# Third pass of a four-layer graph kernel: fp16 mixer, accumulator read among the experts, and a reordered first block

## The diff under test

In pass 3 the three mixer matmuls become `mixer_layer` (already used in pass 1): three fp16 products for each, so ScalarE writes a high part and VectorE a low part of each layer's input, and the third product waits for the low part. `mean` of a block moves from the head of the next round to behind step 8 of the experts, and the last two expert steps of a round take the first two strips of the next round's block. In pass 1 `split_mixer("mlp2_w")` and the reading of block 0 (`mean(0)`, `row_sums(0)`) move ahead of strips 2 to 5 of block 1, TensorE's wait on `w_split` moves behind its first two strips, and `prepare()`, which now splits the pass-3 mixer weights too, moves to the end of the pass. Gate steps of the last block and the last projection of pass 2 change places.

```diff
@@ -31 +31 @@
 KEEP = (4, 5, 8)
-EXPERT_FRONT = (2, 2, 2)
-EXPERT_FILL = (0, 1, 1, 0, 1, 0, 1, 1, 0, 1, 0, 0)
+EXPERT_FRONT = (2, 2, 1)
+EXPERT_FILL = (1, 1, 0, 1, 0, 1, 0, 1, 0, 0, 0, 0)
 LATE = {12: G, 13: 12, 14: 13}
@@ -498 +498 @@
                             degrees(b - 1)
+                            pe.wait_ge(w_split, 3)
                             mlp(b - 1, 0)
@@ -523 +524 @@
             ins.then_inc(prep_pe, 1)
-            pe.wait_ge(w_split, 3)
             with pe.Fori(1, NB - 1) as b:
@@ -707 +707 @@
                         chunk_project(b, a, 2)
-                fill(14, G)
+                if not seam:
+                    fill(14, G)
                 if before:
...
                     chunk_project(b, a, 3)
-            pe.wait_ge(w_split, 6)
+                if seam:
+                    fill(14, G)
+            pe.wait_ge(w_split, 9)
             iter1(1, True, True)
@@ -767 +770 @@
                 if l == 0:
-                    wait(pe, p2["z_sb"], a + 1)
                     wait(pe, p2["acc"], C * (E * a - 1)) if bk is b2 else wait(pe, p2["gb"], a)
                 wait(pe, p2["h"], 3 * a + l)
-                mm(bk[:], pc("mlp1_w", l * D, (l + 1) * D), z_t[:] if l == 0 else hid[l - 1][:]).then_inc(p2["mlp_ps"], 1)
+                wait(pe, mix_hi, 3 * (a + NB) + l + 1)
+                mixer_layer(bk, "mlp1_w", l, 3 * (a + NB) + l + 1).then_inc(p2["mlp_ps"], 1)
@@ -810 +813 @@
                 a = b - 1
-                at = 0
+                at = 2
...
-                fill(1)
-                for l in range(3):
+                for l, n in enumerate((2, 1, 1)):
                     mixer(a, l, b2)
-                    fill(1)
+                    fill(n)
                 mixed(a)
@@ -830 +832 @@
                 route(a)
-                fill(1)
                 for e in range(E + 4):
...
                         fill(EXPERT_FILL[e])
+                        if e >= E + 2:
+                            adjacency(2, b + 1, e - E - 2, e - E - 1, feat16, p2["z_sb"])
                         continue
@@ -850 +853 @@
+                only = isinstance(a, int) and a == NB - 1
                 if e < E:
...
                     expert_mid(a, e - 2)
-                if e == 1:
+                if e == (2 if only else 1):
                     gate_turned(a)
-                if e == 3:
+                if e == (4 if only else 3):
                     gate_bias(a)
...
+            adjacency(2, 1, 0, 2, feat16, p2["z_sb"])
             iter2(1)
@@ -930 +935 @@
             make_hi(act, 0, 0, 8, G)
-            make_hi(act, 0, 1, 0, LEAD0)
+            make_hi(act, 0, 1, 0, 2)
...
-                mean(b - 1)
+                if isinstance(b, int) and b == 1:
+                    mean(0)
+                    make_hi(act, 0, 1, 2, LEAD0)
+                else:
+                    mean(b - 1)
                 turned(b)
@@ -947 +956 @@
             act.wait_ge(prep_dve, 2)
-            with act.Fori(1, NB - 1) as b:
+            iter0(1)
+            make_hi(act, 0, 2, 0, LEAD0)
+            with act.Fori(2, NB - 1) as b:
                 iter0(b)
...
             iter0(NB - 1)
-            make_hi(act, 1, 0, 0, LEAD)
+            make_hi(act, 1, 0, 0, 2)
             mean(NB - 1)
+            make_hi(act, 1, 0, 2, LEAD)
             layer(NB - 1, 0)
@@ -1060 +1072 @@
                 wait_block_used(act, 2, a)
+                wait(act, mix_lo, 3 * (a + NB))
+                A(z_t[:], acc_ps[:], ACT.Identity, scale=gain[:, 0:1]).then_inc(p2["z_sb"], 1)
+            def mean_hi(a):
                 wait(act, p2["mlp_ps"], 3 * a)
-                A(z_t[:], acc_ps[:], ACT.Identity, scale=gain[:, 0:1]).then_inc(p2["z_sb"], 1)
+                wait(act, p2["z_sb"], a + 1)
+                A(mix16[0][:, 0], z_t[:], ACT.Copy).then_inc(mix_hi, 1)
...
                     wait(act, p2["mg_ps"], a)
+                else:
+                    A(mix16[l + 1][:, 0], bk[:], ACT.Relu, bias=pc("mlp1_b", l, l + 1)).then_inc(mix_hi, 1)
                 A(hid[l][:], bk[:], ACT.Relu, bias=pc("mlp1_b", l, l + 1)).then_inc(p2["h"], 1)
@@ -1106 +1126 @@
                 a = b - 1
-                mean(a)
                 for l in range(3):
@@ -1114 +1133 @@
                         mean(b)
+                        mean_hi(b)
                     experts(a, e, last)
+                    if not last and e == E:
+                        mean(b)
+                    if not last and e == E + 1:
+                        mean_hi(b)
                     if last and 4 <= e < 7:
...
             act.wait_ge(prep_pool, 8)
+            mean(0)
+            mean_hi(0)
             iter2(1)
@@ -1232 +1258 @@
                 V.tensor_tensor(w16[:, 1], w_stage, w16[:, 0], ALU.subtract).then_inc(w_split, 1)
+                split_mixer("mlp1_w", 6)
@@ -1308 +1335 @@
             make_lo(dve, 0, 0, 14, G)
-            make_lo(dve, 0, 1, 0, LEAD0)
+            split_mixer("mlp2_w", 0)
+            make_lo(dve, 0, 1, 0, 2)
+            row_sums(0)
+            make_lo(dve, 0, 1, 2, LEAD0)
...
-                row_sums(b - 1)
+                if not isinstance(b, int) or b > 1:
+                    row_sums(b - 1)
                 mean_lo(b - 1)
@@ -1331 +1362 @@
-            split_mixer("mlp2_w", 0)
             iter0(1, True)
...
             make_lo(dve, 0, 2, LEAD0 - 2, LEAD0)
-            prepare()
             with dve.Fori(2, NB - 1) as b:
@@ -1352 +1381 @@
             support_lo(NB - 1)
-            make_lo(dve, 1, 0, 10, 12)
             layer_lo(NB - 1, 1)
+            prepare()
             make_lo(dve, 1, 0, 12, 14)
@@ -1532 +1561 @@
+            def inputs_lo(a, l):
+                wait(dve, mix_hi, 3 * (a + NB) + l + 1)
+                if l == 0:
+                    wait(dve, p2["z_sb"], a + 1)
+                else:
+                    wait(dve, p2["h"], 3 * a + l)
+                V.tensor_tensor(mix16[l][:, 1], z_t[:] if l == 0 else hid[l - 1][:], mix16[l][:, 0], ALU.subtract).then_inc(mix_lo, 1)
             def mixed(a):
@@ -1611 +1649 @@
                     gathered(a, step - 5)
-                if step == 3:
+                only = isinstance(a, int) and a == NB - 1
+                if step == (4 if only else 3):
                     biased(a)
...
                     hidden_lo(a, step)
-                if step == 1:
+                if step == (2 if only else 1):
                     gate_parts(a)
...
                 a = b - 1
+                inputs_lo(a, 1)
+                inputs_lo(a, 2)
                 mixed(a)
@@ -1630 +1671 @@
                     experts(a, step, last)
+                    if step == E + 3 and not last:
+                        inputs_lo(b, 0)
+                    if last and 3 <= step < 6:
+                        inputs_lo(b, step - 3)
                     if last and step == 8:
@@ -1653 +1698 @@
             expert_parts()
+            inputs_lo(0, 0)
             iter2(1)
...
```

## The program it belongs to

```python
# layernorm before each layer; D = 128, E = 8 experts
def gnn0(h):                       # pass 1 takes deg, pass 2 this product
    a = adj + eye(N); r = a.sum(1) ** -0.5
    return (r[:, None] * a * r[None, :]) @ (h @ W.T + b)
def mamba2(h): ...                 # chunked state-space layer, runs in pass 2
def gnn1(h, x2):
    def conv(x, eps, W, b):        # "mixer": three layers after adj @ x
        ax = adj @ x
        h = ax + (1 + eps) * ax
        for i in range(3):
            h = relu(h @ W[i].T + b[i])
        return h
    m = concatenate((conv(h, eps1, W1, b1), conv(x2, eps2, W2, b2)), axis=1)
    return m @ Wm.T + bm           # x2 half in pass 1, h half in pass 3
def moe(h):                        # pass 3; all experts, softmax gate
    w = softmax(h.mean(0) @ Wr + br)
    return sum(w_e * (relu(bn2(relu(bn1(h @ W1_e)) @ W2_e)) @ Wo_e + bo_e))
x = x + gnn0(ln(x), adj); x = x + mamba2(ln(x))
x = x + gnn1(ln(x), x2);  x = x + moe(ln(x)[None])     # the mean is over a batch of one
```

## Where the time went without the edit

| quantity | value |
|---|---|
| time, median of three runs | 1046.13 us |
| the profiled execution's own time | 1049.78 us |
| its span | 1047.9 us |
| TensorE (PE) busy | 984.1 us, 94% of the span |
| VectorE (DVE) busy | 735.9 us, 70% |
| ScalarE (ACT) busy | 601.7 us, 57% |
| chain that ended last | PE 60%, DVE 11%, ACT 11%, issue 9%, DMA 6% |
| passes in the trace | pass 1 to about 290 us; pass 3 from about 700 us |

### Its profile

The page is one execution under the profiler, slowest core; times in us unless marked ns, Lnnn a source line. Parts: engine busy times, 40 slices in busy tenths (PEclk is TensorE's granted clock), DMA queues, the critical chain, the costliest instruction groups (busy, mean ns, idle before and its releaser), DMA issues.

```text
span 1047.9 us, 19845 instructions
## 1 busy us (share of the span) xinstructions
PE 984.1 (94%) x5862; PEld 530.3 (51%) x5862; DVE 735.9 (70%) x1684; ACT 601.7 (57%) x933; POOL 297.5 (28%) x363
## 2 busy tenths in 40 slices
PE   4779999999897999999999999999999999999997
PEld 1334444444343556565655656564555555555464
DVE  4768888888637677969697877655746646557366
ACT  4566677667544554747373745442855837648266
POOL 0415443355121435353535343251001010010100
PEclk9978999999999999999999999999999999999999
DMA  9999999999699685949595865727475574665500
GB/s 370 415 388 376 347 398 398 405 405 409 264 410 390 220 304 182 342 170 364 183 365 182 313 235 207 271 96 234 146 248 189 193 248 151 231 204 169 188 1 21
DMA packets 75561, 278.54 MB, mean 266 GB/s; under 512 B 8448, under 2 KB 8448, under 8 KB 75136
## 3 DMA queue, kind: packets, MB, share of 16 engines
q1 hardware_dynamic: 74304, 270.57, 70.6%
q10 hardware_dynamic: 576, 5.38, 1.3%
q0 software_dynamic: 640, 2.10, 0.5%
HBM read 208.80 MB, written 69.21 MB: 265 GB/s over the span
## 4 chain that ended last, share of the span: by engine, by line
PE 60%; DVE 11%; ACT 11%; issue 9%; DMA 6%; POOL 1%; SPq 1%; DVEq 1%; ACTq 0%; POOLq 0%
PE acc_ps L398 33%; PE b_ps L398 23%; DMA ring<-adj_dram 6%; ACT wide L1094 3%; ACT union L1092 3%; DVE x L1608 2%; ACT union L1103 1%; DVE union L1444 1%; DVE halves L335 1%; PE b_ps L606 1%; ACT wide L1105 1%; PE tr_ps L398 1%; DVE x L1410 1%; PE b_ps L559 1%; PE tr_ps L429 1%
## 5 line engine op out<-in xcount | busy, mean ns | idle before, releaser
L335 DVE TENSOR_TENSOR halves<-ring,halves 128x1024 f16<-128x1024 f32 x128 | 157.9, 1260 | 50.7 <-ACT halves L327 50.5
L398 PE MATMUL acc_ps<-ring,feat 128*128 128x512 f16 x768 | 183.1, 381 | 3.8 <-DVE feat L1392 2.9
L327 ACT ACTIVATE halves<-ring 128x1024 f16<-128x1024 f32 x128 | 131.0, 1051 | 57.1 <-DMA ring<-adj_dram 31.4
L398 PE MATMUL acc_ps<-halves,feat 128*128 128x512 f16 x384 | 95.6, 402 | 25.9 <-DVE halves L335 15.3
L398 PEld LDWEIGHTS acc_ps<-ring,feat 128*128 128x128 f16 x768 | 73.5, 99 | 88.0 <-issue 14.8
L261 POOL TENSOR_TENSOR spare<-neg_half 128x1 f32<-128x1 f32 x72 | 78.3, 1088 | 139.3 <-DVE deg L1261 81.0
L398 PE MATMUL acc_ps<-halves,sup 128*128 128x512 f16 x384 | 90.7, 379 | 9.1 <-DVE halves L335 6.4
L335 DVE TENSOR_TENSOR union<-ring,union 128x1024 f16<-128x1024 f32 x64 | 80.5, 1275 | 15.7 <-ACT union L327 15.6
L1672 POOL TENSOR_TENSOR rstd<-var,neg_half 128x4 f32<-128x4 f32 x24 | 31.9, 1328 | 206.1 <-DVE var L1149 206.1
L398 PE MATMUL acc_ps<-union,feat 128*128 128x512 f16 x384 | 88.3, 379 | 0.8 <-DVE union L335 0.8
L398 PE MATMUL acc_ps<-ring,sup 128*128 128x512 f16 x384 | 89.0, 379 | 0.0
(11 more groups left out here) (236 smaller groups left out, 1831.5 us busy)
## 6 DMA issues: line engine op xcount, KB each, us to landing
ring<-adj_dram SPq DMA_DIRECT2D x192, 512.0 KB, 7.0
ring<-saved_halves SPq DMA_DIRECT2D x192, 512.0 KB, 4.9
saved_halves<-halves SPq DMA_DIRECT2D x96, 512.0 KB, 6.5
saved_halves<-union SPq DMA_DIRECT2D x32, 512.0 KB, 6.7
side<-x_dram SPq DMA_DIRECT2D x4, 512.0 KB, 6.5
out_dram<-x POOLq DMA_DIRECT2D x8, 256.0 KB, 3.9
x<-x_dram ACTq DMA_DIRECT2D x1, 1792.0 KB, 15.2
par<-par_dram ACTq DMA_DIRECT2D x1, 1666.5 KB, 10.0
```

Of the source, the lines that this page charges most:

```text
L327: nc.scalar.activation(buffer(ph, q)[:, 0], ring[:, q % SLOTS], ACT.Copy).then_inc(hi_done, 1)
L335: dve.tensor_tensor(buffer(ph, q)[:, 1], ring[:, q % SLOTS], buffer(ph, q)[:, 0], ALU.subtract).then_inc(lo_done, 1)
L398: return nc.tensor.matmul(o, l, r, start=start, stop=stop, **k)
```

## Expected

The prediction took TensorE to bound both places changed, with DMA limiting the pass-1 gain. From 1046 us it took 8 us for pass 1 and 4 us for pass 3: 1034 us, 8 times in 10 between 1024 and 1043 us.

## Timing with the edit

Change in run time: +0.4%.

With the change the kernel takes 1052.94 us (median of 20 runs, 1051.13 to 1068.17), beside 1049.53 us for the kernel before (20 runs, 1045.12 to 1052.74). The ratio is 1.004, 95% interval 1.0025 to 1.0054: slower by 0.4%, where 1034 us and faster had been predicted. The profiled execution took 1055.10 us, its span is 1052.9 us.

The account below looks back on a forecast made before the run.

Parts of the forecast that it names:

- 8 us won in pass 1: Pass 1: fewer TensorE waits at the seam of the first two blocks and for `colsum`, limited by DMA; 8 us in all.
- 4 us in pass 3: Pass-3 mixer: fp16 instead of float32 saves about 5 us over 24 layers, less 1 us for waits on low parts.
- the 10.6 us for which TensorE stands before its second block: Seam of pass 1's first two blocks: TensorE waits for VectorE's split mixer weights; about 8 us of 10.6 counted as won.
- 2 us from a wait for `colsum`: Pass 1, block 2: moving `prepare()` out of the way removes a further wait of about 2 us.
- gave some back for the DMA: Pass 1: DMA share 0.99 at 384 GB/s against 419 leaves some 8% in hand, so most of the gain is kept.
- Three fp16 products cost 0.2 us less than a float32 matmul: Pass-3 mixer: three fp16 matmuls take 0.79 us against 1.0 us for float32, about 5 us over 24 layers.
- The 1 us that the forecast took off for such waits: Pass-3 mixer: 1 us deducted for waits on low parts, as a layer passes through two ScalarE and one VectorE step.
- strips between to cover: Pass-3 mixer: strips between layers were to cover the ScalarE and VectorE steps, leaving 1 us of waits.

## Review

### Why the prediction was wrong

The forecast was 1034 us: 8 us won in pass 1 and 4 us in pass 3, from a start of 1046 us. The first term held in size and the second turned round.

- **Pass 1, 8 us won: right in size, in part by luck.** The forecast took 8 us from the 10.6 us for which TensorE stands before its second block, 2 us from a wait for `colsum`, and gave some back for the DMA. With the pass-1 part alone the kernel took 1039.13 us beside 1048.50 us: 9.4 us less by the medians, 8.1 us by the ratio (0.9923, 0.9893 to 0.9953). The terms were others. In the trace of the whole change the wait of 10.6 us is gone and the first block of pass 1 is read 7.7 us earlier. Block 1 gives 1.9 us back, with a new wait of 3.9 us in it. Block 2 gains 5.6 us, not 2, since with the wait for `colsum` went the low granted clock behind it (0.73 from 100 to 110 us, now 1.00). The last block gains 2.5 us that no term had: ScalarE now reads it after two strips of the next pass, not four, and a wait of 2.7 us for that fell to 0.2. That makes 14.0 us. The DMA took none of it back in the blocks between, which take 31.2 us in both kernels. The seam to pass 2 did: 4.6 us, where TensorE now waits 2.5 us for `colsum` with a clock of 0.66 behind it (280 to 285 us), and 1.25 us for a strip that VectorE makes late, after `prepare()`.
- **Three fp16 products cost 0.2 us less than a float32 matmul: right, and worth nothing.** From one start to the next they cost 0.64 us, the float32 matmul 0.86 us. But the third layer took 1.17 us with its waits, so the three together saved about 0.1 us a round (a round is the time for one block of pass 3). With the mixer put back to float32 a round of the changed kernel took 44.44 us instead of 44.35. The 1 us that the forecast took off for such waits was too little: 0.53 us a round went there alone.
- **The step that failed: the new order of the strips stands in the sum at nothing.** The forecast held that TensorE bounds pass 3 and has "strips between to cover" its waits, and gave no price to moving those strips. TensorE was busy almost all of a round, but in the last expert steps ScalarE was just as full: 32 activations at 0.66 us, 21 us of a round of 42.6 us. A strip among the last steps costs nothing there, since TensorE would wait anyway; a strip elsewhere costs 1.3 us. Before, strips stood at expert steps 1, 2, 4, 6, 7 and 9; the change has them at steps 0, 1, 3, 5 and 7, so that steps 8 and 9 have none, and puts two behind the first mixer layer. The strips at steps 0 and 1 also hold up ScalarE, which stands idle for 0.4 and 0.7 us until TensorE delivers, so that the last steps come later. In place of the 4 us won, pass 3 lost 12.0 us from its first to its last accumulator read.

The main cause of the slower time is this order of the strips in pass 3. With the pass-1 part and the order alone, float32 mixer and late read kept, the kernel took 1055.80 us against 1039.13 us without the order: 16.7 us, 2.8 us a round (45.41 against 42.59). One strip put back among the last expert steps of the changed kernel brought 5.7 us (1047.24 us, 1.2 us a round). In the whole change the loss is smaller than 16.7 us: with the same order and the float32 mixer, the early read of the accumulator, which lets a strip stand before the last expert's output, brought a round from 45.41 to 44.44 us. A settled round of the whole change is 1.76 us longer than with the pass-1 part alone. Counted from start to start on TensorE, its expert matmuls have 1.6 us of that, the router's 0.2 us, and the mixer, with the waits before it, nothing.

Putting all strips back is no remedy for the change, and the theory that expected 1040 to 1043 us from it fell. The kernel took 1052.80 us: the expert waits went (3.5 us in all instead of 11.0), but the mixer's chain from ScalarE through VectorE to TensorE then had one strip for cover in the second layer and waited, 3.8 us and more a round for three layers instead of 2.6. Most of that wait is not the chain's own latency: VectorE's subtraction for the second layer then ran beside an addition on GpSimd and took 1.52 to 1.75 us, where it takes 0.69 us by itself. So either step without the other, the new order or the fp16 mixer (with the read and one strip moved along) in the old one, was enough to use up what pass 1 had won, and the two losses do not add.

Not settled: no run moved GpSimd's addition away from the subtraction with the strips as before, and none moved only the strips at expert steps 0 and 1, so what each of these would bring is not measured.

### What to carry to other kernels

Work that fills gaps (here the strips) has a price by place: here it was nearly free where TensorE would have waited for ScalarE and cost its full 1.3 us elsewhere. So before moving it, look in order of time at which engine has no gaps around the place that it leaves, and which engine it holds up at the place that it takes. A cheaper operation that hands its input through two more engines needs such work to cover its own latency, and what it takes from another stage has to be charged to it. Two independent parts of a change are worth timing apart: here one brought about 9 us and the other took back more.

### What the runs showed of the hardware

VectorE's subtraction of two 128x512 operands from SBUF took 0.69 us by itself, also when it ended 0.05 us before a GpSimd addition of two SBUF operands (1.27 us) started. When the two overlapped it took 1.19 to 2.34 us, by how much of the addition it met, and ended 0.55 to 0.57 us after the addition, in 13 rounds of three kernels. The Trainium skill, page "SBUF — State Buffer", section "Who interferes with whom", says that a VectorE instruction with two SBUF inputs contends with a GpSimd instruction that reads SBUF, through a shared read interface; the trace agrees as far as one engine's being held up goes.

ScalarE's activation from PSUM, 128x512 with scale and bias per partition, had a length of 0.78 us after a pause, and grew to 0.95 us in the record as a run of them went on, while their starts stayed 0.66 us apart: in such a run the distance of the starts is the cost, not the length. The Trainium skill, page "ScalarE: Activation LUTs", section "What ACT_TABLE_LOAD costs", gives figures from which I estimate 186 + 0.833 x 512 + 2 x 93 = 799 ns for one, and 93 ns of overlap, so about 0.71 us each; the trace has 0.78 and 0.66 us.
